# The ramp of a one-core attention and adapter kernel: small loads, first splits and first matmuls in another order

## Chip, cores and metric

One core of one Trainium2 chip. The metric is the device time of one launch in microseconds; lower is better. All times below are microseconds unless marked ns.

## What is computed

The reference, cut to what matters (16 batches of 256 tokens, 128 features, 8 heads of 16, 8 adapters picked from 32):

```python
x = layernorm(x)                                  # for both branches, x itself is kept for the sum
# attention branch, H = 8, dk = 16
xn = layernorm(x) * gamma + beta
q, k = heads(xn @ Wq + bq), heads(xn @ Wk + bk)
v = (xn @ Wv + bv).reshape(B, S, H, D).transpose(0, 2, 1, 3)
p = softmax(einsum('bhsd,bhtd->bhst', q, k) / sqrt(dk))
att = einsum('bhst,bhtd->bhsd', p, v)
att = att.reshape(S, B, D, H).sum(axis=-1).reshape(B, S, D)
# adapter branch
ffn = einsum('k,kod,bsd->bso', weights, W[ids], x) + einsum('k,ko->o', weights, b[ids])
out = x_in + att + ffn
```

The sum over the last axis after the reshape lets the kernel sum groups of columns of Wv beforehand, so that the values of a head have 16 columns.

## The kernel before

The work runs batch by batch, each engine with its own hand-written order; semaphores tie the orders together. For a batch n the steps are:

- Statistics of the tokens on VectorE (`tile_sums`, `tile_means`, lines 643 to 654), square roots on ScalarE for the first three groups (`roots`, 497), normalised tokens z on VectorE for batches in `EARLY_Z` (0, 1, 3, 4) and on GpSimd for the others (`normalize`, 699 and 365). The tokens come in five loads (`STATS`, 199), of 1, 2, 4, 3 and 6 batches at 128 KB each.
- TensorE transposes z (`transposes`, 962, into the bank zt_ps), ScalarE copies it to SBUF (`tokens`, 547), TensorE projects it to queries and keys (`queries_keys`, 978, f32, each matmul shown as two), ScalarE adds the bias (`queries_keys`, 553).
- Queries and keys are split into three bf16 parts (high, middle, low). The high part is ScalarE's; the rest is VectorE's for batches below `EARLY_SPLIT`, here batch 0 alone, out of PSUM (`split`, 712), and GpSimd's for the others, which needs an f32 copy that ScalarE writes besides (`split`, 374; lines 564 and 565).
- SyncE writes the parts to DRAM (`write_parts`, 253) and reads them back in another layout as a stack of 96 rows (`read_stack`, 272; three reads, for batch 0 three for each half of the heads).
- TensorE computes the scores of a head into max_ps (`score`, 905), VectorE takes the row maxima (`maximum`, 736). A score waits for the maximum two before it, since there are two banks. After eight heads the maxima are transposed (`maxima`, 972), ScalarE writes their high part, VectorE the low one, and SyncE copies both as two more rows into the stack (`write_rows`, 292).
- TensorE computes the scores again with these rows (`shifted`, 918), which gives scores less their maxima, ScalarE takes the exponential (`exponential`, 539), TensorE multiplies with the values (`product`, 944), VectorE and GpSimd finish (`attended`, `divide`, `mixture`, `add_tokens`).

Once for all batches: the bias in the order of the heads needs the columns of bq and bk (`bias_in_order_of_heads` and `biases`); the adapters are mixed to one matrix by eight matmuls (`mixing`, 897), with tiles that SyncE (0 to 5) and ScalarE (6 and 7) fetch (`load_adapters`, 238; each fetch reads an index into a register first); the columns of Wv are summed by eight matmuls with the identity (`value_weights`, 880), into a bank shared with exp_ps[1]; the output's bias comes from `mixed_biases` (889 and 529). `keep_warm(count)` (863) issues matmuls of 512 columns over zeros whose result nobody reads.

The orders stand at the ends of the engine functions: SyncE from 307, GpSimd from 458, ScalarE from 586, VectorE from 801, TensorE from 1006. The first 12 scores come before the main loop; inside the loop, step (i, u) issues the scores ahead, then the shifted score of batch i, head u (1042 to 1058). All SyncE transfers use one hardware queue, ScalarE's another. PSUM is fully used: a bank taken for something early must be free of its later use.

## Time and profile before

| | us |
|---|---|
| median of 3 runs | 171.19 |
| lowest, highest | 169.94, 171.43 |
| the profiled execution | 170.94 |
| its span on the core | 169.1 |
| TensorE busy in the span | 149.5 (88%) |
| VectorE busy | 126.1 (75%) |
| ScalarE busy | 114.0 (67%) |
| GpSimd busy | 108.6 (64%) |

Times in the rows further down count from the start of the span. PE is TensorE, PEld its weight loads, DVE VectorE, ACT ScalarE, POOL GpSimd; a q behind the name is the engine's sequencer, as where it issues DMAs (SPq, ACTq). A bracket at the end of a row is the engine's idle time ahead of the instruction and what ended it. "issue" is time in which the engine waited for nothing that the profile shows. L741 is line 741. A row with x4 merges four instructions.

### The profile page before, as it was taken

How to read it: one execution, taken by the hardware profiler on the slowest of the kernel's cores; microseconds unless marked ns; L12 is line 12 of the kernel's file. 1: busy time of each engine (PE TensorE's matmuls, PEld its weight loads, DVE VectorE, ACT ScalarE, POOL GpSimd, SP SyncE). 2: the span in 40 equal slices, each digit the busy share in tenths (PEclk: the TensorE clock that was granted, in tenths of full speed). 3: DMA queues.
4: the chain of work that ended last, by engine and by line, in shares of the span. 5: the costliest groups of instructions: out<-in, count | busy, mean ns of one | idle time of the engine just before them, and what ended most of it. 6: DMA issues, size and time to landing. Idle time of an engine off the chain costs nothing.

```text
span 169.1 us, 3824 instructions
## 1 busy us (share of the span) xinstructions
PE 149.5 (88%) x1263; PEld 94.8 (56%) x1263; DVE 126.1 (75%) x320; ACT 114.0 (67%) x278; POOL 108.6 (64%) x164
## 2 busy tenths in 40 slices
PE   4788898877889798998999999999999999999770
PEld 1534785644456565746666766767664646555330
DVE  2649268579949797979686969797979889797134
ACT  3333733769467686958797978879797767568760
POOL 7055892667879587788999879797938404042240
PEclk9999999999999999999999999999999999999997
DMA  2767589949876869494949595939695939010111
GB/s 62 222 202 206 136 225 224 166 115 271 180 146 142 173 149 197 114 201 111 185 129 195 129 186 142 219 87 192 159 231 124 214 82 168 22 33 0 37 31 31
DMA packets 28769, 24.68 MB, mean 146 GB/s; under 512 B 3580, under 2 KB 25348, under 8 KB 28750
## 3 DMA queue, kind: packets, MB, share of 16 engines
q1 hardware_dynamic: 27532, 24.30, 63.1%
q10 hardware_dynamic: 1186, 0.14, 0.5%
q8 instruction: 10, 0.16, 0.5%
q14 instruction: 9, 0.07, 0.2%
q0 software_dynamic: 32, 0.00, 0.0%
HBM read 15.87 MB, written 8.39 MB: 143 GB/s over the span
## 4 chain that ended last, share of the span: by engine, by line
PE 45%; issue 16%; POOL 14%; DVE 10%; DMA 7%; ACT 4%; ACTq 1%; POOLq 1%; SPq 0%; DVEq 0%
PE max_ps L914 10%; PE out_ps L957 8%; PE qk_ps L989 7%; PE exp_ps L935 7%; DVE nmax L741 6%; DMA stack<-nmax_low 4%; PE vy_ps L1002 3%; POOL result L397 3%; DMA bqk_col<-in_L_attn_bk_dram 3%; POOL normed L389 2%; POOL summed L406 2%; PE exp_ps L885 2%; PE vy_ps L989 2%; PE zt_ps L968 2%; ACT qk L565 2%
## 5 line engine op out<-in xcount | busy, mean ns | idle before, releaser
L741 DVE TENSOR_REDUCE nmax<-max_ps 128x2 f32<-128x512 f32 x128 | 81.7, 673 | 14.1 <-PE max_ps L914 13.9
L544 ACT ACTIVATE probs<-exp_ps 128x512 f32<-128x512 f32 x122 | 69.6, 594 | 24.1 <-PE exp_ps L935 22.7
L914 PE MATMUL max_ps<-stack 96*128 96x256 bf16 x256 | 49.3, 275 | 5.6 <-DVE nmax L741 5.0
L935 PE MATMUL exp_ps<-stack 98*128 98x256 bf16 x244 | 46.5, 272 | 2.2 <-DMA stack<-nmax_low 2.0
L914 PEld LDWEIGHTS max_ps<-stack 96*128 96x128 bf16 x256 | 19.3, 97 | 30.6 <-DVE nmax L741 13.1
L957 PE MATMUL out_ps<-probs,values 128*32 128x256 f32 x496 | 33.2, 385 | 0.0
L380 POOL TENSOR_TENSOR rest<-qk,parts 128x512 f32<-128x512 f32 x15 | 17.4, 1159 | 18.6 <-ACT parts L566 18.6
L935 PEld LDWEIGHTS exp_ps<-stack 98*128 98x128 bf16 x244 | 23.1, 98 | 8.0 <-DMA stack<-nmax_low 3.3
L389 POOL TENSOR_TENSOR normed<-att,rden 128x256 f32<-128x256 f32 x15 | 9.3, 620 | 23.0 <-DVE rden L799 23.0
L957 PEld LDWEIGHTS out_ps<-probs,values 128*32 128x32 f32 x496 | 13.0, 109 | 11.8 <-issue 4.0
L792 DVE STREAM_TRANSPOSE att<-out_ps 128x512 f32<-128x512 f32 x15 | 10.7, 717 | 11.8 <-PE out_ps L957 11.8
L371 POOL TENSOR_SCALAR z<-x_flat,mean_var,rstd 128x128 f32<-128x128 f32 x24 | 18.9, 797 | 0.1
L384 POOL TENSOR_TENSOR parts<-rest,parts 128x512 bf16<-128x512 f32 x15 | 17.4, 1159 | 1.2
L1002 PE MATMUL vy_ps<-w_vy,zt_sb 128*128 128x256 f32 x64 | 16.6, 381 | 0.5 <-DVE adapters L761 0.5
L565 ACT ACTIVATE qk<-qk_ps,bias_qk 128x256 f32<-128x256 f32 x26 | 12.4, 479 | 4.1 <-PE qk_ps L989 4.1
L566 ACT ACTIVATE parts<-qk_ps,bias_qk 128x256 bf16<-128x256 f32 x28 | 13.3, 478 | 2.2 <-PE qk_ps L989 2.2
L1002 PEld LDWEIGHTS vy_ps<-w_vy,zt_sb 128*128 128x128 f32 x64 | 10.8, 189 | 1.9 <-issue 0.7
L397 POOL TENSOR_TENSOR result<-normed,summed 128x256 f32<-128x256 f32 x15 | 10.9, 725 | 1.2
L406 POOL TENSOR_TENSOR summed<-adapters,x_flat 128x256 f32<-128x256 f32 x16 | 11.6, 727 | 0.0
L551 ACT ACTIVATE zt_sb<-zt_ps 128x256 f32<-128x256 f32 x16 | 6.2, 388 | 6.9 <-PE zt_ps L968 4.9
L865 PE MATMUL max_ps<-zeros,ident_bf 128*128 128x512 bf16 x19 | 8.4, 563 | 2.1 <-POOL ident_bf L352 2.1
L761 DVE SCALAR_TENSOR_TENSOR adapters<-vy_ps,ratio,out_bias 128x128 f32<-128x128 f32 x32 | 9.5, 332 | 0.6 <-ACT values L582 0.6
(108 smaller groups left out, 156.1 us busy)
## 6 DMA issues: line engine op xcount, KB each, us to landing
parts_dram<-parts SPq DMA_DIRECT2D x15, 384.0 KB, 5.3
stack<-parts_dram SPq DMA_DIRECT2D x15, 384.0 KB, 4.7
stack<-parts_dram SPq DMA_DIRECT2D x15, 256.0 KB, 5.4
stack<-parts_dram SPq DMA_DIRECT2D x17, 128.0 KB, 5.6
out_dram<-result SPq DMA_DIRECT2D x15, 128.0 KB, 4.5
x_flat<-in_L_attn_x_dram SPq DMA_DIRECT2D x1, 768.0 KB, 6.3
x_flat<-in_L_attn_x_dram SPq DMA_DIRECT2D x1, 512.0 KB, 7.4
wv_sb<-in_L_attn_Wv_dram SPq DMA_DIRECT2D x1, 512.0 KB, 8.1
```

The source lines that it names most:

```text
L371: pool.tensor_scalar(z[:, n % 4, t, :], x_sb[:, tile, :], mean_var[:, tile * 2:tile * 2 + 1], rstd[:, 1, tile:tile + 1], ALU.subtract, ALU ...
L380: pool.tensor_tensor(rest_n, qk_n, high, ALU.subtract).then_inc(split_late, 1)
L384: pool.tensor_tensor(low, rest_n, middle, ALU.subtract).then_inc(split_late, 1)
L397: pool.tensor_tensor(result[:, n % 2, :, :].rearrange("p t d -> p (t d)"), normed[:, n % 2, :, :].rearrange("p t d -> p (t d)"), summed[:, ...
L544: nc.scalar.activation(probs[:, u, :, :], shifted_bank(n * H + u)[:, :, :], ACT.Exp, scale=SCALE)\
L565: nc.scalar.activation(qk32[:, n % PARTS, side, :], made, ACT.Identity, bias=bias)
L741: nc.vector.tensor_reduce(nmax[:, n % 2, u * TT:(u + 1) * TT], max_ps[u % 2][:, :, :], AX.X, ALU.max, negate=True).then_inc(max_done, 1)
L914: last = nc.tensor.matmul(max_ps[u % 2][:, t, :], stack[0:STACK, s, 0, u, t * P:(t + 1) * P], stack[0:STACK, s, 1, u, :], start=True, stop ...
L935: last = nc.tensor.matmul(shifted_bank(m)[:, t, :], stack[:, s, 1, u, t * P:(t + 1) * P], stack[:, s, 0, u, :], start=True, stop=True)
L957: last = nc.tensor.matmul(out_half(n, group)[j * A:(j + 1) * A, :], values[:, n % VALUES, t, u, :], probs[:, u, t, :], start=(t == 0), sto ...
L989: last = nc.tensor.matmul(qk_bank(n)[:, side, :], w[:, :], zt_sb[:, n % TOKENS, :], start=True, stop=True)
L1002: last = nc.tensor.matmul(vy_ps[:, t, :], zt_sb[:, n % TOKENS, t * P:(t + 1) * P], w_vy[:, :], start=True, stop=True)
```

## The change

- SyncE: the columns of bq and bk are loaded here, behind Wk, and no longer by ScalarE. Adapters 4 and 5 are fetched behind the write of batch 0. The second half of batch 0 is read behind the write of batch 1. The last token load stands ahead of the write of batch 3.
- ScalarE: the loads of mix_col and bv_sb, the last adapter, the bias operands and the mixed adapters' copy come later.
- `EARLY_SPLIT` is 2: VectorE splits batch 1 too, out of PSUM. Batch 4 leaves `EARLY_Z`: GpSimd normalises it.
- VectorE: the statistics of the fourth group come behind the first eight maxima.
- TensorE: more warm-up matmuls, now into max_ps[0]; Wv's sum (now in max_ps[1], the second score waits for its copies) ahead of the mixing; the bias matmuls, projections and transposes between the first scores in a new order.

```diff
--- before.py
+++ after.py
@@ -19,7 +19,7 @@
 STACKS, SCRATCHES, TOKENS, VALUES, PARTS = 5, 8, 8, 6, 4
 
 
-EARLY_Z, EARLY_SPLIT, EARLY_QK = (0, 1, 3, 4), 1, 4
+EARLY_Z, EARLY_SPLIT, EARLY_QK = (0, 1, 3), 2, 4
 
 
 def build(nc, x, Wq, bq, Wk, bk, Wv, bv, gamma, beta, W, b, ids, weights, out):
@@ -126,7 +126,7 @@
         rstd_ps = exp_ps[0][:, 1, 0:NT]
         bits_ps = exp_ps[0][:, 1, NT:NT + ROOTS].rearrange("p (a n) -> p a n", a=2)
         rest_ps = exp_ps[1]
-        wv_ps = exp_ps[1][:, 0, 0:H * G]
+        wv_ps = max_ps[1][:, 0, 0:H * G]
 
         vbias_ps, abias_ps, adapt_ps = out_ps[:, 0:P], out_ps[:, P:2 * P], out_ps[:, 2 * P:3 * P]
         bias_heads_ps, bias_ps = out_ps[:, 3 * P:3 * P + 2], out_ps[:, 3 * P + 2:3 * P + 4]
@@ -269,7 +269,7 @@
                     split_done(sp, n, 3)
                     sp.dma_start(kept, made).then_inc(parts_stored[n % PARTS], 16)
 
-            def read_stack(n):
+            def read_stack(n, lo=0, hi=H):
                 if n >= B:
                     return
                 s = n % STACKS
@@ -279,15 +279,14 @@
                 sp.wait_ge(parts_stored[n % PARTS], 16 * (n // PARTS + 1))
 
 
-                for heads in ((range(0, HALF), range(HALF, H)) if n == 0 else (range(0, H),)):
-                    row, lo, hi = 0, heads.start, heads.stop
-                    for count in (3, 2, 1):
-                        sp.dma_start(
-                            stack[row:row + count * DK, s, :, lo:hi, :].rearrange("r a h s -> r a (h s)"),
-                            scratch[n % SCRATCHES, 3 - count:3 + count, :]
-                            .rearrange("(a r) (k n) -> (r k) a n", a=2, k=DK)[:, :, lo * S:hi * S])\
-                          .then_inc(first_half if n == 0 and lo == 0 else stack_loaded[s], 16)
-                        row += count * DK
+                row = 0
+                for count in (3, 2, 1):
+                    sp.dma_start(
+                        stack[row:row + count * DK, s, :, lo:hi, :].rearrange("r a h s -> r a (h s)"),
+                        scratch[n % SCRATCHES, 3 - count:3 + count, :]
+                        .rearrange("(a r) (k n) -> (r k) a n", a=2, k=DK)[:, :, lo * S:hi * S])\
+                      .then_inc(first_half if hi < H else stack_loaded[s], 16)
+                    row += count * DK
 
             def write_rows(n):
                 s = n % STACKS
@@ -307,23 +306,27 @@
             load_tokens(0)
             sp.dma_start(wq_sb[:, :], Wq).then_inc(qk_loaded, 16)
             sp.dma_start(wk_sb[:, :], Wk).then_inc(qk_loaded, 16)
+            for side, bias in enumerate((bq, bk)):
+                sp.dma_start(bqk_col[:, side:side + 1], bias.rearrange("(p a) -> p a", a=1)).then_inc(bias_loaded, 16)
             load_tokens(1)
             load_tokens(2)
             sp.dma_start(wv_sb[:, :], Wv).then_inc(wv_loaded, 16)
-            load_adapters(sp, 0, 6)
+            load_adapters(sp, 0, 4)
             load_tokens(3)
             write_parts(0)
+            load_adapters(sp, 4, 6)
             sp.wait_ge(ones_set, 1)
             sp.dma_start(stack[STACK:ROWS, :, 1, :, :].rearrange("r s h n -> r s (h n)"), ones_bf[:, :])\
               .then_inc(ones_rows, 16)
-            read_stack(0)
+            read_stack(0, 0, HALF)
             write_parts(1)
+            read_stack(0, HALF, H)
             write_parts(2)
             read_stack(1)
             read_stack(2)
             write_rows(0)
+            load_tokens(4)
             write_parts(3)
-            load_tokens(4)
             read_stack(3)
             write_parts(4)
             for i in range(0, B + 1):
@@ -462,11 +465,11 @@
                 .then_inc(abias_loaded, 16)
             pool.wait_ge(z_early, 2 * TT)
             normalize(2)
-            split(1)
             split(2)
+            normalize(4)
             normalize(5)
+            split(3)
             normalize(6)
-            split(3)
             output_bias()
             split(4)
             variances(3)
@@ -488,8 +491,6 @@
             act.dma_start(gamma_col[:, :], gamma.rearrange("(p a) -> p a", a=1)).then_inc(qk_loaded, 16)
             act.wait_ge(ones_ready, 1)
             nc.scalar.activation(warm[:, 0:1], ones[:, 0:1], ACT.Sqrt)
-            for side, bias in enumerate((bq, bk)):
-                act.dma_start(bqk_col[:, side:side + 1], bias.rearrange("(p a) -> p a", a=1)).then_inc(bias_loaded, 16)
             act.dma_start(mix_all[:, :], weights.rearrange("(a k) -> a k", a=1).to_broadcast([P, K]))\
                .then_inc(mix_loaded, 16)
             act.dma_start(ids_col[:, :], ids.rearrange("(k a) -> k a", a=1)).then_inc(ids_loaded, 16)
@@ -523,11 +524,10 @@
                 nc.scalar.activation(w_vy[:, 0:D], wv_ps, ACT.Copy, scale=gamma_col[:, :]).then_inc(wv_summed, 1)
 
             def mixed():
-                act.wait_ge(mixed_in_psum, 1)
+                act.wait_ge(mixed_in_psum, 2)
                 nc.scalar.activation(w_vy[:, D:2 * D], adapt_ps, ACT.Copy).then_inc(mixed_in_sbuf, 1)
 
             def mixed_biases():
-                act.wait_ge(mixed_in_psum, 2)
                 nc.scalar.activation(adapter_bias[:, :], abias_ps, ACT.Copy).then_inc(mixed_in_sbuf, 1)
 
                 for t in range(TT):
@@ -585,30 +585,30 @@
 
             roots(0)
             weights_in_order()
-            act.dma_start(mix_col[:, :], weights.rearrange("(k a) -> k a", a=1)).then_inc(mix_col_loaded, 16)
-            act.dma_start(bv_sb[:, :], bv.rearrange("(n j) -> n j", j=H)).then_inc(bv_loaded, 16)
             tokens(0)
             load_adapters(act, 6, 7)
             queries_keys(0, 0)
             roots(1)
             queries_keys(0, 1)
-            load_adapters(act, 7, K)
-            bias_operands()
+            act.dma_start(mix_col[:, :], weights.rearrange("(k a) -> k a", a=1)).then_inc(mix_col_loaded, 16)
+            act.dma_start(bv_sb[:, :], bv.rearrange("(n j) -> n j", j=H)).then_inc(bv_loaded, 16)
             tokens(1)
             queries_keys(1, 0)
             queries_keys(1, 1)
+            load_adapters(act, 7, K)
             tokens(2)
-            value_biases()
+            bias_operands()
             queries_keys(2, 0)
             queries_keys(2, 1)
+            value_biases()
             roots(2)
             nc.scalar.activation(warm[:, 1:2], ones[:, 0:1], ACT.Exp)
-            mixed()
             value_weights()
             tokens(3)
             tokens(4)
             queries_keys(3, 0)
             queries_keys(3, 1)
+            mixed()
             queries_keys(4, 0)
             maxima(0)
             queries_keys(4, 1)
@@ -712,6 +712,7 @@
             def split(n):
                 low, middle, high = parts[:, n, 0:6:5, :], parts[:, n, 1:5:3, :], parts[:, n, 2:4, :]
                 dve.wait_ge(qk_in_sbuf, 2 * n + 2)
+                release(dve, split_early, 4 * n)
                 for side in range(2):
                     nc.vector.scalar_tensor_tensor(rest_ps[:, side, :], qk_bank(n)[:, side, :], bias_qk[:, side:side + 1],
                                                    parts[:, n, 2 + side, :], ALU.add, ALU.subtract).then_inc(split_early, 1)
@@ -814,19 +815,19 @@
             deviations(1)
             normalize(1)
             split(0)
+            split(1)
             value_biases()
             dve.wait_ge(x_loaded[2], 16)
             tile_statistics(*STATS[2])
             variances(2)
             deviations(2)
             normalize(3)
-            normalize(4)
             ratios()
-            dve.wait_ge(x_loaded[3], 16)
-            tile_sums(*STATS[3])
             for m in range(H):
                 maximum(m)
             maxima_low(0)
+            dve.wait_ge(x_loaded[3], 16)
+            tile_sums(*STATS[3])
             tile_means(*STATS[3])
             variances(3)
             seeds(3)
@@ -862,7 +863,7 @@
 
             def keep_warm(count):
                 for _ in range(count):
-                    nc.tensor.matmul(max_ps[1][:, :, :].rearrange("p t s -> p (t s)"), ident_bf[:, :], zeros[:, :].bitcast(BF16), start=True, stop=True,
+                    nc.tensor.matmul(max_ps[0][:, :, :].rearrange("p t s -> p (t s)"), ident_bf[:, :], zeros[:, :].bitcast(BF16), start=True, stop=True,
                                      skip_group_check=True)
 
             def bias_in_order_of_heads():
@@ -880,7 +881,6 @@
             def value_weights():
 
                 pe.wait_ge(wv_loaded, 16)
-                split_done(pe, 0, 3)
                 for j in range(H):
                     last = nc.tensor.matmul(wv_ps, ident[:, :], wv_sb[:, :].rearrange("p (n j) -> p j n", j=H)[:, j, :],
                                             start=(j == 0), stop=(j == H - 1))
@@ -905,6 +905,8 @@
             def score(m):
                 n, u = m // H, m % H
                 s = n % STACKS
+                if m == 1:
+                    pe.wait_ge(wv_summed, 2)
                 if m == 0:
                     pe.wait_ge(first_half, 16 * LOADS)
                 if u == (HALF if n == 0 else 0):
@@ -923,8 +925,6 @@
                         if n == 0:
                             pe.wait_ge(ones_rows, 16)
                     m = n * H + u
-                    if n == 0 and u == 1:
-                        pe.wait_ge(wv_summed, 2)
                     if m < LAST_HEADS + 2:
                         release(pe, exp_done, m - 1)
                     elif m < LAST_HEADS + 4:
@@ -981,8 +981,8 @@
                     pe.wait_ge(zt_in_sbuf, n + 1)
                     if n == 0:
                         pe.wait_ge(weights_ready, 2)
-                    if n == 2:
-                        split_done(pe, 0, 1)
+                    if n in (2, 3):
+                        split_done(pe, n - 2, 1)
 
                     release(pe, qk_in_sbuf, 2 * (n - 1) if n <= EARLY_QK else 2 * n)
                     for side, w in enumerate((wqg, wkg)):
@@ -1005,39 +1005,41 @@
 
             keep_warm(7)
             bias_in_order_of_heads()
+            keep_warm(1)
             transposes(0)
             biases()
             keep_warm(1)
             queries_keys(0)
-            keep_warm(4)
+            keep_warm(5)
             transposes(1)
+            keep_warm(2)
+            queries_keys(1)
             keep_warm(1)
-            queries_keys(1)
             transposes(2)
-            keep_warm(1)
+            keep_warm(2)
             queries_keys(2)
-            keep_warm(2)
+            value_weights()
             mixing()
-            value_weights()
             keep_warm(3)
             score(0)
             score(1)
             transposes(3)
             score(2)
+            mixed_biases()
             score(3)
+            queries_keys(3)
+            score(4)
             transposes(4)
-            score(4)
-            queries_keys(3)
             score(5)
-            mixed_biases()
             score(6)
             queries_keys(4)
             score(7)
             maxima(0)
+            score(8)
             values_adapters(0)
-            score(8)
+            score(9)
             transposes(5)
-            for m in range(9, FIRST_SCORES):
+            for m in range(10, FIRST_SCORES):
                 score(m)
             for i in range(0, B + 1):
                 for u in range(H):
```

## Rows read from the trace of the kernel before

**Rows 1.** Page, busy time of each engine, share of the span.

```profile
PE 149.5 (88%) x1263; PEld 94.8 (56%) x1263; DVE 126.1 (75%) x320; ACT 114.0 (67%) x278; POOL 108.6 (64%) x164
```

**Rows 2.** Busy us by stretches: length, PE, PEld, DVE, ACT, POOL, clock, DMA, GB/s.

```profile
45.00:50.00 5.00, 3.66 (x34) 2.04 (x33) 2.67 (x5) 2.76 (x6) 4.17 (x6) 1.00 0.65 143
...
90.00:100.00 10.00, 10.00 (x93) 6.86 (x95) 8.16 (x16) 8.19 (x20) 9.13 (x13) 1.00 0.81 168
```

**Rows 3.** Chain of waits, 0 to 60 us: start, length, what.

```profile
2.66 4.35 DMA bqk_col<-in_L_attn_bk_dram
...
8.34 1.74 PE qk_ps L989 x4
...
13.53 2.09 PE vy_ps L989 x4
...
17.53 1.13 PE qk_ps L989 x4
...
20.88 3.72 PE exp_ps L885 x16
...
25.25 0.23 PE max_ps L914 x2
...
33.47 2.99 DMA stack<-nmax_low
...
36.50 0.39 PE exp_ps L935 x2
...
42.55 4.54 DMA stack<-nmax_low
...
47.14 0.39 PE exp_ps L935 x2
```

**Rows 4.** Timeline of TensorE, ramp: start, length, instruction.

```profile
5.38 0.56 PE L872 MATMUL out_ps<-beta_col,wk_sb 128*128 128x1 f32 x2
...
9.86 1.91 PE L865 MATMUL max_ps<-zeros,ident_bf 128*128 128x512 bf16 x4
12.36 0.69 PE L968 MATMUL zt_ps<-ident,z 128*128 128x128 f32 x2 [0.59 <-DVE z L703]
...
24.42 0.83 PE L865 MATMUL max_ps<-zeros,ident_bf 128*128 128x512 bf16 x3
```

**Rows 5.** Timeline of ScalarE, 4 to 8 us.

```profile
4.91 2.60 ACTq L589 DMA_DIRECT2D bv_sb<-in_L_attn_bv_dram  x1
...
7.56 0.38 ACT L551 ACTIVATE zt_sb<-zt_ps 128x256 f32<-128x256 f32 x1 [2.06 <-issue]
```

**Rows 6.** Timeline of SyncE's issues, 4 to 40 us.

```profile
4.85 7.07 SPq L242 DMA_DIRECT2D wsel<-in_L_ffn_W_dram  x6
...
17.85 2.69 SPq L285 DMA_DIRECT2D stack<-parts_dram  x6
...
35.67 0.55 SPq L251 DMA_DIRECT2D x_flat<-in_L_attn_x_dram  x1
38.36 1.26 SPq L285 DMA_DIRECT2D stack<-parts_dram  x3
```

**Rows 7.** Timeline of VectorE, 12 to 39 us.

```profile
12.23 0.87 DVE L716 SCALAR_TENSOR_TENSOR exp_ps<-qk_ps,bias_qk,parts 128x256 f32<-128x256 f32 x2
...
13.86 0.69 DVE L721 TENSOR_TENSOR parts<-exp_ps,parts 128x512 bf16<-128x512 f32 x1
...
22.70 1.26 DVE L645 BATCH_NORM_STATS2 bn<-x_flat 128x6 f32<-128x128 f32 x6
...
38.02 3.21 DVE L741 TENSOR_REDUCE nmax<-max_ps 128x2 f32<-128x512 f32 x5 [0.82 <-PE max_ps L914]
```

**Rows 8.** Timeline of GpSimd, tokens of batch 2.

```profile
13.33 1.58 POOL L371 TENSOR_SCALAR z<-x_flat,mean_var,rstd 128x128 f32<-128x128 f32 x2
```

**Rows 9.** DMA issues starting at 17.85 and at 35.67: KB, us to landing.

```profile
stack<-parts_dram SPq DMA_DIRECT2D x1, 192.0 KB, 2.9
...
x_flat<-in_L_attn_x_dram SPq DMA_DIRECT2D x1, 768.0 KB, 6.3
```

## Prediction

> **What bounds the kernel now.** I read the page first, then busy time by stretches, then the chain of waits over the first 60 us, and last the timelines of single engines. The page gives TensorE 149.5 us of 169.1 [rows 1], but that share is an average over two parts. From 90 to 100 us TensorE is busy for 10.00 of 10.00 us, while from 45 to 50 it is busy for only 3.66 [rows 2]. So behind the ramp the work of TensorE sets the end, and the change leaves that work alone: what it is worth is how much earlier the ramp hands over. I use three gates, all from the chain [rows 3]:
>
> - T0, the first score matmul: 25.25.
> - E0, the first shifted score (batch 0): 36.50, released by the low half of the row maxima, a copy issued at 33.47 that took 2.99.
> - E8, the first shifted score of batch 1: 47.14, released by the same kind of copy, issued at 42.55, 4.54 long. Everything in TensorE's order stands behind it. VectorE's next maximum does too, so a shift of E8 goes through to the end one for one.
>
> On the way to T0 the chain runs: bias columns landed 7.01 (2.66 + 4.35), projections of batch 0 at 8.34, of batch 1 from 13.53 for 2.09, of batch 2 from 17.53 for 1.13, two warm-ups and the mixing up to 20.88 (2.2 together), the sum over Wv from 20.88 for 3.72, then warm-up matmuls to 25.25 [rows 3].
>
> **The change part by part.**
>
> *Bias columns on SyncE, and ScalarE's small loads later.* In the profile TensorE ended the two bias matmuls at 5.94 (5.38 + 0.56), then idled for the bias columns, and ScalarE copied the first transposed tokens only at 7.56, because the issue of bv_sb held it from 4.91 for 2.60 [rows 4, 5]. With both gone, TensorE runs from 5.94: one warm-up (0.43 each: four started at 9.86 end at 11.77 [rows 4]), the transposes (0.69 in the row at 12.36 [rows 4]), the bias product (as the bias matmul at 5.38, 0.56 [rows 4]), another warm-up of 0.43. That is 2.1, so the projections start at about 8.0 instead of 8.34. The statistics of batches 1 and 2 wait for a token load that is now issued behind the bias columns, but ScalarE cannot serve them before it has read the first projection, which covers that. Gain 0.35. From above it is bounded by 0.8, if only the wait for the landing counted (7.01 less 5.94, less the added warm-up); from below by -0.5, if the columns land as late and the warm-up is added.
>
> The row shows the bias column on ScalarE's queue taking 4.35 us to land beside large token loads [rows 3]. The Trainium skill (DMA: Bandwidth & Descriptors, section Issuing engines are not separate DMA queues) says that all issuers share the same engines and that another issuer saves only issue time. By that rule the move alone would save nothing here, and only the place ahead of the token loads could. Without the sentences of this paragraph the sum stands.
>
> The moved bv_sb issue can stall ScalarE once more, now ahead of the second transposed tokens. Bounds: 0 (the big loads are through by then) to 2.60. I take 0, since it is now issued after about 10 us.
>
> *More warm-up matmuls.* Up to 16 us TensorE runs at its 1.2 GHz level: 512 columns take 0.43 (four from 9.86 to 11.77). Later they take 0.22 (three from 24.42 span 0.83 with the last one's tail), the 2.4 GHz level [rows 4]. The throttle row still says 1.00, so the pace of the columns is the better witness. Before the rise TensorE had pauses, 0.59 of them at 12.36 [rows 4] and the long one before the bias product. The change closes both: TensorE has work from 5.94 to 12 almost without a gap. I expect full level before the projections of batch 1. Those then cost 1.13 instead of 2.09 [rows 3]: 0.96; the transposes and warm-ups beside them give 0.3 more, against the one warm-up added. Bounds: 0 and 1.9 (also batch 0's 1.74 halved).
>
> *Batch 1 split on VectorE out of PSUM.* ScalarE writes two tiles instead of four, but fetches the last adapter there. From the end of the projections (15.62) to those of batch 2 (17.53) ScalarE's path took 1.9 [rows 3]. The four activations and the token copy lie in it, so two less are worth at most 0.7; one adapter fetch is 7.07 / 6 = 1.2 on SyncE [rows 6], less on ScalarE, where the register read runs beside a running instruction. Range -0.7 to +0.5; I take 0. VectorE takes on a split of 2.3 us (12.23 to 14.55 [rows 7]) ahead of the statistics of the next tiles. Those had slack, since ScalarE's square root came only behind batch 2's projections. GpSimd loses that split and gains one normalisation, 1.58 like the row at 13.33 [rows 8], which is no more than the split took on VectorE; it starts no later, since its mixing weights are now asked for earlier. Batch 2's tokens, ready at 14.91 on GpSimd, are now only just early enough: the transposes would want them at about 14.3. That costs no more than 0.6, hidden as long as ScalarE's 1.9 above is the longer way.
>
> *Wv's sum, mixing and two warm-ups.* The sum and the mixing change places, the same work both ways, and the two warm-ups behind batch 2's projections, 2 x 0.22 = 0.43 [rows 4], now stand before them, where TensorE waited anyway. Gain 0.43.
>
> Sum to T0: 0.35 + 0.96 + 0.3 + 0.43 = 2.0, so T0 at about 23.2. Is the first half of batch 0 there? Its reads were issued from 17.85 [rows 6] and took 2.9 each [rows 9]; with three issues in 1.3 the last lands 3.9 behind the first. Now two adapter fetches (2.4) and the ones stand between the last write and the reads, but they fill the wait for that write, which itself is issued earlier. I expect the reads again at about 17.9, so landed at 21.8: 1.4 us of cover. Beyond that, each us that they slip would move T0.
>
> *Behind T0: statistics after the maxima.* The 1.26 us of sums of the row at 22.70 moves from VectorE's idle time to a place ahead of the ninth maximum [rows 7]. TensorE issues E0 behind the 13th score, which waits for the 11th maximum, so E0 comes up to 1.3 later after T0. VectorE had 0.82 of idle time behind E0 [rows 7], and it stands idle again before E8, so of this nothing reaches E8 unless the copies of E8 come sooner than before. Between 0 and 1.3; I take 0 on its own.
>
> *Token load ahead of batch 3's write.* Before, the write of batch 3 went out right behind the copy of 33.47, the 768 KB token load after it at 35.67, and the read back at 38.36, which waited for the write [rows 3, 6]: the load filled the time from write to read. Now the load goes first (6.3 us to landing [rows 9]), then write, then read, then the write of batch 4, and only then the copies that release E8. The bytes ahead of these copies are the same; added is the gap while SyncE waits for the write's landing. Against it, the load can start as soon as the queue has drained. Bounds: 0, and 6.4 (R3 below). I take 0.7, nearer to 0, because bytes are most of it.
>
> Net: 2.0 - 0.7 = 1.3 to the better. The profiled execution took 170.94 us, of which 169.1 are span; that is 0.25 under the median of 171.19. So 170.94 - 1.3 = 169.6.
>
> **The rivals.**
>
> *R1, the level does not rise in time.* If TensorE goes to 2.4 GHz no earlier than before, 1.26 of the gain is gone, and the added warm-ups cost their slow 0.43 where they bind. 2.0 - 1.26 = 0.7, less 0.7 for the copies: 170.9, no change. For it: the engine was busy from 8.34 to 11.77 without a rise [rows 3, 4]. Against it: those pauses are now closed. The Trainium skill (TensorE: Matmul & The Clock Gate, Part 1) has it that sustained activity releases the throttle and that the moment varies from run to run. By that rule both this rival and the forecast occur, in different executions.
>
> *R2, the transfers fall better.* The copies of E8 land as before relative to T0 (cost 0), and T0 gains 2.5, because batch 0's projections gain the 0.8 of the bound. 170.94 - 2.5 = 168.4.
>
> *R3, slower: the token load in front of batch 3.* If the write gets going only once the load is through, the load costs most of its length. Counted from T0: the load is issued at 8.9 (right behind the copy, 33.47 + 0.6) and lands 6.3 later at 15.2 [rows 9]. The write needed at most 4.3 from there to the read (38.36 less 34.1): 19.5. From that read to E8 it was 8.8, in which the old load still ran for 3.6 (35.67 + 6.3 = 42.0): so 5.2 to 8.8, and E8 at 24.7 to 28.3 where it was at 47.14 - 25.25 = 21.9. The price is 2.8 to 6.4; I take 3.5, near the low end, since the write is queued before the load ends. It decides against the change from where it exceeds the 2.0 won at T0: 170.94 - 2.0 + 3.5 = 172.4. For it: the copy at 42.55 already took 4.54 against 2.99 of the one at 33.47, so this queue is full there. Against it: the queue moves several transfers side by side.
>
> **How the numbers follow.** Forecast 0.50, R1 0.20, R2 0.18, R3 0.12. A measurement of this kernel tells about 1% from no change, so faster means below 169.5 and slower above 172.9. The forecast lies next to the border, a little under half of it on the fast side: faster 0.24 + 0.18 from R2 + 0.02 from R1 = 0.44. Slower is R3's upper part (0.06) and a stall of ScalarE on bv_sb together with R1 (0.03): 0.09. The rest, 0.47, is no change. The range leaves the outer parts of R2 and R3 out: 167.9 to 172.0.
>
> **What would show it.** Projections of batch 0 starting near 8.0; the projections of batch 1 at 1.1 to 1.3 instead of 2.09; T0 near 23.2; E0 12 to 12.6 behind T0 instead of 11.25; E8 22 to 23.2 behind T0 instead of 21.9. Behind E8 the two traces should run in parallel to the end. I would be wrong if E8 sits more than 24 behind T0 (R3), if batch 1's projections still take 2 us (R1), if ScalarE is held by the issue of bv_sb, or if the lead at E8 does not reach the end.

## The result, and the profile after

The changed kernel takes 172.36 us in the median (170.36 to 176.01, 20 executions), the kernel before 170.53 on the same chips (169.41 to 171.57, 20). The ratio is 1.0079, 95% interval 1.0052 to 1.0106: slower by a little under 1%, where 1.3 us of gain were forecast, and 172.36 lies above the range as well. (Here and below medians are over all executions, while ratios and intervals leave out those more than 1.5% above the fastest of their kernel, 7 of the 20 here.) Every ratio is to the kernel before on the same chip, so the price of a part is read from the ratios.

The profiled execution after took 171.21 us, span 169.4, against 170.94 and 169.1 before. So it is one of the better ones of its kernel, 1.15 under the median; the profile of before lies 0.4 from its median. The trace shows where the gain went; the rest of the loss is only seen in the experiments.

The page of after, busy time (as [rows 1]):

```profile
PE 148.7 (88%) x1266; PEld 94.9 (56%) x1266; DVE 127.8 (75%) x322; ACT 113.0 (67%) x276; POOL 107.1 (63%) x163
```

TensorE is 0.8 us less busy than before; only the ramp changed. Two stretches of after (as [rows 2]):

```profile
45.00:50.00 5.00, 3.75 (x36) 2.13 (x34) 2.72 (x6) 2.70 (x6) 4.05 (x6) 1.00 0.70 157
90.00:100.00 10.00, 10.00 (x94) 6.88 (x95) 8.11 (x16) 8.13 (x20) 9.12 (x13) 1.00 0.77 168
```

From 45 to 50 TensorE is busy for 3.75 us (3.66 before), from 90 to 100 for all of it, as before. The chain of waits of after, 0 to 60 us (as [rows 3]):

```profile
2.69 5.20 DMA bqk_col<-in_L_attn_bk_dram
...
9.22 1.71 PE qk_ps L989 x4
...
14.38 1.02 PE vy_ps L989 x4
...
17.13 1.13 PE qk_ps L989 x4
18.26 3.72 PE max_ps L885 x16
21.98 1.79 PE out_ps L901 x16
23.77 0.65 PE max_ps L866 x3
24.41 0.23 PE max_ps L916 x2
...
42.70 4.46 DMA stack<-nmax_low
...
47.20 0.39 PE exp_ps L935 x2
```

T0 is 24.41, 0.84 earlier than before. E0 is 36.65 (below). E8 is 47.20, which is 0.06 *later* than before. So the whole lead is lost between T0 and E8: that distance grew from 21.9 to 22.8. In this execution all of it is lost ahead of E0: from T0 to E0 it is 12.24 (11.25 before), from E0 to E8 10.55 (10.64 before). Behind E8 the traces run in parallel but for 0.2 us, lost between 122 and 164 us.

The timeline of TensorE after, in pieces (as [rows 4]):

```profile
8.22 0.55 PE L879 MATMUL out_ps<-bias_heads,to_rows 128*128 128x2 f32 x2 [1.40 <-DVE bias_heads L726]
...
9.02 1.06 PE L989 MATMUL qk_ps<-zt_sb,wqg 128*128 128x256 f32 x2
...
14.26 0.70 PE L989 MATMUL vy_ps<-zt_sb,wqg 128*128 128x256 f32 x2
...
36.65 0.39 PE L935 MATMUL exp_ps<-stack 98*128 98x256 bf16 x2
```

TensorE still waits for the bias columns, 1.40 us. But the 2.4 GHz level is there before batch 1's projections: 0.70 for the two matmuls at 14.26, where those at 9.02 took 1.06.

VectorE after, the wait for the bias columns and the statistics of batches 1 and 2 (as [rows 7]):

```profile
7.91 0.16 DVE L726 TENSOR_TENSOR bias_heads<-out_ps,bqk_col 128x2 f32<-128x2 f32 x1 [2.31 <-DMA bqk_col<-in_L_attn_bk_dram]
9.38 0.87 DVE L645 BATCH_NORM_STATS2 bn<-x_flat 128x6 f32<-128x128 f32 x4 [1.30 <-DMA x_flat<-in_L_attn_x_dram]
```

The columns came at 7.89 (7.01 before), and the token load queued behind them at 9.38; before, VectorE took these statistics at 7.11 without a wait.

SyncE's issues after (as [rows 6]):

```profile
32.54 0.58 SPq L297 DMA_DIRECT2D stack<-nmax_low  x1
33.16 0.58 SPq L251 DMA_DIRECT2D x_flat<-in_L_attn_x_dram  x1
33.79 1.46 SPq L270 DMA_DIRECT2D parts_dram<-parts  x1
39.87 1.26 SPq L284 DMA_DIRECT2D stack<-parts_dram  x3
41.17 0.43 SPq L270 DMA_DIRECT2D parts_dram<-parts  x1
41.74 0.51 SPq L294 DMA_DIRECT2D stack<-nmax_high  x1
42.70 0.50 SPq L297 DMA_DIRECT2D stack<-nmax_low  x1
```

Batch 0's low copy goes out 0.93 earlier than before (32.54 against 33.47), yet batch 3 is read back 1.51 later (39.87 against 38.36): it waits for batch 3's write, which stands behind the 768 KB load. The low copy of batch 1, which releases E8, is issued at 42.70 against 42.55, and took 4.46 against 4.54.

In this execution the late read did not hold that copy's issue. VectorE had the low rows only then:

```profile
42.40 0.27 DVE L748 TENSOR_TENSOR nmax_low<-zt_ps,nmax_high 16x128 bf16<-16x128 f32 x1
```

The copy goes out 6.05 behind E0, exactly as before (42.55 - 36.50). So what reached E8 here is the delay of E0, that is, the late statistics on VectorE.

### The profile page after: what moved, and what is told of

Its sections match the earlier page's. It is cut to its first block, busy times and chain, and to the rows that moved or that the text cites. A ratio compares the mean times of both kernels' runs of the same rounds, so it can differ in the third digit from the quotient of the medians.

```text
span 169.4 us, 3830 instructions
## 1 busy us (share of the span) xinstructions
PE 148.7 (88%) x1266; PEld 94.9 (56%) x1266; DVE 127.8 (75%) x322; ACT 113.0 (67%) x276; POOL 107.1 (63%) x163
## 4 chain that ended last, share of the span: by engine, by line
PE 45%; issue 16%; POOL 14%; DVE 12%; DMA 6%; ACT 3%; SPq 1%; POOLq 1%; ACTq 0%; DVEq 0%
PE max_ps L916 10%; PE out_ps L957 8%; PE qk_ps L989 7%; PE exp_ps L935 7%; DVE nmax L742 7%; DMA bqk_col<-in_L_attn_bk_dram 3%; PE vy_ps L1002 3%; DMA stack<-nmax_low 3%; POOL result L400 3%; POOL normed L392 2%; POOL summed L409 2%; PE max_ps L866 2%; PE max_ps L885 2%; PE zt_ps L968 1%; POOL rest L383 1%
## 5 line engine op out<-in xcount | busy, mean ns | idle before, releaser
L383 POOL TENSOR_TENSOR rest<-qk,parts 128x512 f32<-128x512 f32 x14 | 16.2, 1159 | 21.9 <-ACT parts L566 21.9
L935 PEld LDWEIGHTS exp_ps<-stack 98*128 98x128 bf16 x244 | 23.2, 98 | 7.9 <-DMA stack<-nmax_low 3.1
L392 POOL TENSOR_TENSOR normed<-att,rden 128x256 f32<-128x256 f32 x15 | 9.3, 620 | 23.2 <-DVE rden L800 23.2
L374 POOL TENSOR_SCALAR z<-x_flat,mean_var,rstd 128x128 f32<-128x128 f32 x26 | 20.5, 796 | 3.5 <-DVE z L703 3.5
L387 POOL TENSOR_TENSOR parts<-rest,parts 128x512 bf16<-128x512 f32 x14 | 16.2, 1157 | 1.1
L866 PE MATMUL max_ps<-zeros,ident_bf 128*128 128x512 bf16 x22 | 9.3, 545 | 2.1 <-POOL ident_bf L355 2.1
```

The source lines that it names most:

```text
L374: pool.tensor_scalar(z[:, n % 4, t, :], x_sb[:, tile, :], mean_var[:, tile * 2:tile * 2 + 1], rstd[:, 1, tile:tile + 1], ALU.subtract, ALU ...
L383: pool.tensor_tensor(rest_n, qk_n, high, ALU.subtract).then_inc(split_late, 1)
L387: pool.tensor_tensor(low, rest_n, middle, ALU.subtract).then_inc(split_late, 1)
L935: last = nc.tensor.matmul(shifted_bank(m)[:, t, :], stack[:, s, 1, u, t * P:(t + 1) * P], stack[:, s, 0, u, :], start=True, stop=True)
```

## The experiments

The theory was that R3's mechanism costs more than T0 gains. The rivals: the bias columns on SyncE, the late statistics, the level of TensorE, and the split on VectorE. T0, E8 and the read-back of batch 3 are read from each profile.

**First round: the change with one part undone, or all three.** a1 puts the bias columns back on ScalarE:

```diff
-            for side, bias in enumerate((bq, bk)):
-                sp.dma_start(bqk_col[:, side:side + 1], ...)
...
             nc.scalar.activation(warm[:, 0:1], ones[:, 0:1], ACT.Sqrt)
+            for side, bias in enumerate((bq, bk)):
+                act.dma_start(bqk_col[:, side:side + 1], ...)
```

> The changed kernel, with the loads of the bias columns issued by ScalarE again. In the changed kernel they took 5.20 us from their issue at 2.69 and VectorE used them at 7.91, against 7.03 before, and the next token load was used at 9.38 instead of 7.11. Theory 1 (the columns ahead of the tokens on SyncE's queue are what ate the gain of the ramp): bias heads at 7.0 or earlier, projections of batch 0 at 8.3, T0 at 23.6 instead of 24.41, and the median 0.5 to 0.9 under the changed kernel's. Rival (what binds lies behind T0): T0 moves, the time stays within 0.3.

a2 puts the load behind batch 3's write, as before:

```diff
-            load_tokens(4)
             write_parts(3)
+            load_tokens(4)
```

> The changed kernel, with the last token load behind the write of batch 3 again. Theory (my rival R3: the load in front makes the copies of E8 late, more in some executions than in the profiled one): E8 less T0 falls from 22.8 to 22, the median falls by 0.8 to 1.5, and the executions of 173 to 176 us disappear. Rival (the order costs nothing, the copy at 42.70 is bound by VectorE's issue of the low maxima): time within 0.3 of the changed kernel, spread as wide.

a3 takes the fourth group's sums ahead of the first maxima, as before:

```diff
+            dve.wait_ge(x_loaded[3], 16)
+            tile_sums(*STATS[3])
             for m in range(H):
                 maximum(m)
             maxima_low(0)
-            dve.wait_ge(x_loaded[3], 16)
-            tile_sums(*STATS[3])
```

> The changed kernel, with the statistics of the fourth group ahead of the first maximum again. Theory (E0 is now bound by VectorE): E0 less T0 falls from 12.4 to 11.3, and with it E8 by up to 0.8, the time by the same. The statistics would wait for the token load issued at 9.68, which has landed by then. Rival (E8 is bound by the transfers, so E0 is slack): E0 moves by 1.1, E8 by less than 0.2, time the same.

a4 undoes all three; the rest of the change stays.

> All three of the above undone together, so that of the change there remain the split on VectorE, the warm-ups, the order of the matmuls, the adapters' place and the divided read. If the three costs add and my sum was otherwise right, T0 at 23.6, E0 at 34.9, E8 at 45.5, time 1.3 to 1.8 under the kernel before. If the remaining parts hold the loss, the time stays above the kernel before.

b1 is the reverse of a2, the kernel before with only the load moved:

```diff
+            load_tokens(4)
             write_parts(3)
-            load_tokens(4)
```

> The kernel before, with one edit of the change alone: the last token load ahead of the write of batch 3. Theory (this order alone makes the loss and the spread): the read of batch 3 is issued at 40.5 to 41 instead of 38.36, E8 comes at 48 or later instead of 47.14, TensorE idles 2 us or more ahead of it, the median is 1.2 to 2.5 over the kernel before, and single executions are 2 more, because TensorE falls to its 1.2 GHz level in that wait. Rival (it costs only together with the earlier T0 of the change): within 0.5 of the kernel before.

b2 is the change with the edits of a2 and a3 (of the three parts only the bias columns remain), b3 with those of a1 and a2 (only the late statistics remain).

> The changed kernel with the token load and the statistics put back, so that of the three only the bias columns on SyncE remain. Beside the kernel with all three back (169.04) it prices the columns. Theory (they are worth the 0.9 of their later landing at every gate): bias heads at 7.9, T0 0.9 later than with all three back, median 169.9. Rival (later gates hide it): 169.2.

> The changed kernel with the token load and the bias columns put back, so that of the three only the late statistics remain. Theory (1.1 us at E0, partly absorbed before E8): E0 at 36.1, E8 0.3 to 0.8 later than the 45.76 of the kernel with all three back, median 169.4 to 169.8. Rival (nothing of it is absorbed): median 170.1.

Measured ("three parts" are load first, bias columns on SyncE, late statistics; T0 and E8 from the profiles):

```
kernel   of the three parts it has   median us (n)  ratio to before [95%]     T0     E8    E8-T0  of it E0-T0
before   none (nor the rest)          170.53 (20)   1                        25.25  47.14  21.9   11.3
after    all                          172.36 (20)   1.0079 [1.0052, 1.0106]  24.41  47.20  22.8   12.2
a1       load, statistics             172.34 (6)    1.0119 [1.0060, 1.0178]  24.21  48.27  24.1   12.2
a3       load, bias                   173.78 (6)    1.0134 [1.0054, 1.0214]  25.09  48.51  23.4   11.5
a2       bias, statistics             170.57 (12)   1.0003 [0.9970, 1.0036]  24.49  46.22  21.7   12.3
b2       bias                         170.17 (12)   0.9979 [0.9944, 1.0014]  23.85  45.33  21.5   11.2
b3       statistics                   170.70 (12)   1.0023 [0.9990, 1.0056]  23.84  46.55  22.7   12.2
a4       none                         169.04 (12)   0.9923 [0.9888, 0.9959]  23.55  45.76  22.2   11.5
b1       load (nothing else changed)  175.14 (6)    1.0257 [1.0186, 1.0329]  25.73  49.54  23.8   11.4
```

What follows. The four kernels with the load in front are the only ones whose interval lies above 1. Taking it back alone is worth 0.76% or 1.3 us (1.0079 to 1.0003, the intervals apart; 1.8 in the medians), and putting it in alone costs 2.6% or 4.4 us (b1, n = 6). In between it cost 1.6 (b3 to a1) and 2.6 (b2 to a3; 3.6 in the medians). The rest of the change without the three parts is a gain of 1.3 us (a4; 1.5 in the medians). Undoing the bias columns or the statistics while the load stands in front (a1, a3) brings nothing, as their rivals have it. With the load behind, the statistics cost 1.7 (a4 to b3, more than theory or rival allowed) and the bias columns 1.0 (a4 to b2, the intervals overlap a little), but both together 1.4 (a4 to a2). So these two seem not to add, which is only just clear of the noise; they delay the same gates.

The load is not the whole loss, then. The three parts together cost 1.56% or 2.7 us (a4 to after). Undoing the load gives back 1.3 of them and ends at the time of before; the other 1.4 are the bias columns and the late statistics. No run has the load alone on top of a4, so its price there is not known.

How the load does it: SyncE's issues in b1:

```profile
34.58 1.65 SPq L251 DMA_DIRECT2D x_flat<-in_L_attn_x_dram  x1
36.27 0.75 SPq L270 DMA_DIRECT2D parts_dram<-parts  x1
42.27 1.26 SPq L285 DMA_DIRECT2D stack<-parts_dram  x3
43.58 0.42 SPq L270 DMA_DIRECT2D parts_dram<-parts  x1
44.06 0.54 SPq L295 DMA_DIRECT2D stack<-nmax_high  x1
44.64 0.59 SPq L298 DMA_DIRECT2D stack<-nmax_low  x1
```

and in a2:

```profile
33.60 0.38 SPq L270 DMA_DIRECT2D parts_dram<-parts  x1
34.02 0.54 SPq L251 DMA_DIRECT2D x_flat<-in_L_attn_x_dram  x1
36.86 1.26 SPq L284 DMA_DIRECT2D stack<-parts_dram  x3
```

And what the DMA issues in the same stretch took to land (KB, us to landing), in after:

```profile
x_flat<-in_L_attn_x_dram SPq DMA_DIRECT2D x1, 768.0 KB, 5.6
parts_dram<-parts SPq DMA_DIRECT2D x1, 384.0 KB, 6.1
```

and in a2:

```profile
x_flat<-in_L_attn_x_dram SPq DMA_DIRECT2D x1, 768.0 KB, 6.3
parts_dram<-parts SPq DMA_DIRECT2D x1, 384.0 KB, 3.2
```

With the write first (a2), it lands in 3.2 us and the read-back goes out 3.3 behind its issue (3.4 in a4, 4.3 before), while the load runs beside it. With the load in front (after) the same write needs 6.1: issued at 33.79 it lands at 39.9, 1.1 behind the load (33.16 + 5.6), and 1.0 to 1.1 behind it in every kernel here with the load in front. The read-back goes out 6.7 us behind the load's issue in after, 7.2 in a3, 7.5 in a1, 7.7 in b1. Behind the read stand batch 4's write and the copies. In b1 the queue held the low copy back: VectorE had the rows ready at 43.13, and the copy went out at 44.64.

```profile
42.86 0.27 DVE L747 TENSOR_TENSOR nmax_low<-zt_ps,nmax_high 16x128 bf16<-16x128 f32 x1
```

In a3 it was held for 0.8 us, in e3 (below) for 0.7. In the profiles of after, a1 and c1 (below) the copy left as soon as VectorE had the rows, and the order shows only in its landing: 4.5, 4.4 and 4.1 us, against 3.0 in a2, 2.3 in b3 and 2.5 in a4. Before and b2, with the load behind, have 4.5 and 4.2 as well, so this part is less sure. The chain of b1 at E8:

```profile
49.94 1.19 PE qk_ps L989 x4
51.13 0.43 PE max_ps L914 x2
51.56 0.43 PE exp_ps L935 x2
51.98 1.87 PE out_ps L957 x16
...
54.17 0.22 PE exp_ps L935 x2
```

TensorE's timeline in b1 gives the wait ahead of E8:

```profile
49.54 0.39 PE L935 MATMUL exp_ps<-stack 98*128 98x256 bf16 x2 [2.79 <-DMA stack<-nmax_low]
```

E8 is 2.40 later than before. And there is a second cost: behind a pause of 2.79 us the projections start at full pace and end slow (1.19 for four matmuls, 0.87 at the full level), the product takes 1.87 where the one of a4 took 1.00, and from 54.17 the short pairs take 0.22 again. The granted clock of the stretch says the same (columns as in [rows 2]):

```profile
50.00:54.00 4.00, 4.00 (x26) 1.80 (x25) 0.78 (x2) 2.74 (x6) 0.57 (x1) 0.57 0.98 210
```

0.57 instead of 1.00: mostly the 1.2 GHz level. PE stands at x26 there, and at x39 in the same stretch of before. From E8 to the third pair behind it (54.17) it is 4.6 us here, and 3.0 before: 1.6 lost. So 2.4 + 1.6 = 4.0, which is b1's 174.94 less 170.94. a3's profile (an execution of 173.90) has the same behind a pause of 2.28:

```profile
48.51 0.39 PE L935 MATMUL exp_ps<-stack 98*128 98x256 bf16 x2 [2.28 <-DMA stack<-nmax_low]
...
51.07 1.76 PE L957 MATMUL out_ps<-probs,values 128*32 128x256 f32 x16
```

**Is the loss then the level of TensorE?** After's own profile has no such fall, and it is one of the better executions. So a theory stood: the read comes late in every execution, and the fall behind it makes the median. c1 is the change with warm-up matmuls in the wait for E8:

```diff
                     s = n % STACKS
+                    if (n, u) == (1, 0):
+                        pe.wait_ge(exp_done, 7)
+                        for _ in range(4):
+                            nc.tensor.matmul(exp_ps[0][...], ident_bf[:, :], zeros[...], ...)
```

> The changed kernel with four warm-up matmuls (0.9 us at full level) into the free bank exp_ps[0] ahead of the wait of E8; the copies stay as late as they are. Theory (the long executions come from TensorE falling to 1.2 GHz while it waits for the copies): the median falls by 0.3 to 1 against the changed kernel's 172.36, and no execution exceeds 173.5. Rival (the long executions come from transfers that land later still): median and spread as in the changed kernel, or worse by what the warm-ups delay.

Measured: 171.79 (170.99 to 173.55, n = 6), 1.0108 [1.0047, 1.0169]. The median is 0.57 lower, as the theory had it, but the ratio is not told apart from after's 1.0079. Its profile has no fall behind E8 (granted clock 1.00 from 48 to 52), but still reads batch 3 back at 40.44 and reaches E8 at 48.13, right behind the last warm-up. It has a fall behind E0 instead, 0.58 from 36 to 40.

a1, a4 and b3 have such a stretch behind E0 too. It has a price: in these four the low copy of batch 1 goes out 7.1 to 7.4 us behind E0, in before, after, a2 and b2 6.05, because VectorE's maxima wait for slower scores. TensorE in b3:

```profile
36.07 0.38 PE L935 MATMUL exp_ps<-stack 98*128 98x256 bf16 x2
36.30 0.59 PE L989 MATMUL qk_ps<-zt_sb,wqg 128*128 128x256 f32 x2
36.73 0.94 PE L989 MATMUL qk_ps<-zt_sb,wkg 128*128 128x256 f32 x2
37.46 0.63 PE L916 MATMUL max_ps<-stack 96*128 96x256 bf16 x2
...
40.58 0.39 PE L916 MATMUL max_ps<-stack 96*128 96x256 bf16 x2
```

The same pair of projection matmuls takes 0.59 and then 0.94; the level is back at 40.6. Ahead of it TensorE waited from score to score, 1.12 us the longest in that stretch. So three kernels got warm-ups there as well, e3 (the change) in both places:

```diff
+            def keep_level(count):
+                pe.wait_ge(split_early, 8)
+                for _ in range(count):
+                    nc.tensor.matmul(exp_ps[1][...], ident_bf[:, :], zeros[...], ...)
...
+            keep_level(3)
             for m in range(10, FIRST_SCORES):
                 score(m)
+                keep_level(1)
```

> The changed kernel with the five warm-ups ahead of E0 and six (1.3 us) ahead of the wait of E8; the token load stays in front of the write of batch 3. Theory (the loss of this order is the later copies, 1 to 1.5 us, plus falls of the level behind the wait): without falls the median is 171.0 to 171.5 instead of 172.36 and nothing exceeds 172.5. Rival (the falls are rare, the whole loss is late copies): 172.0 or more.

Measured: 173.04 (172.10 to 173.96, n = 6), 1.0137 [1.0084, 1.0190]. TensorE in e3 at E8:

```profile
47.04 1.24 PE L932 MATMUL exp_ps<-zeros,ident_bf 128*128 128x512 bf16 x5
49.06 0.39 PE L946 MATMUL exp_ps<-stack 98*128 98x256 bf16 x2 [0.78 <-DMA stack<-nmax_low]
...
50.69 1.07 PE L968 MATMUL out_ps<-probs,values 128*32 128x256 f32 x16
```

The product at 50.69 takes 1.07: the level held through. Still E8 is at 49.06, batch 3's read at 41.74 (7.9 behind the load's issue), and the time is no better. The theory fell. The fall behind E8 is real and costs 1.6 us where it occurs (b1), but with the level kept in both places the kernel is still as slow as after: the late read and copies remain. That they come later in most executions of after than in its one profile is inferred from the other kernels with the load in front, and not shown.

a4 with the same warm-ups ahead of E0 (e1) asks whether the fall there costs:

> The kernel with the three parts back, and five warm-up matmuls (0.22 each at full level) into the idle bank exp_ps[1] in the stretch ahead of E0, where TensorE waits for VectorE. In that kernel's profile TensorE ran from 35.4 to 38.9 at its 1.2 GHz level. Theory (falls of the level in the thin stretch make a part of the spread): every execution keeps the level, median 168.3 to 168.8 against 169.04, spread under 1. Rival (the level does not depend on this): same median and spread, or slower by up to the 0.5 that the warm-ups delay.

169.30 (168.48 to 170.22, n = 12), 0.9914 [0.9885, 0.9943]: the level behind E0 held in its profile, and the time is a4's. What the kept level gives there, the wait for the copies takes: its profile has 0.80 us of idle time ahead of E8. (Its projections of batch 1 ran at the 1.2 GHz level and T0 is 24.54, so the two profiles differ in more than this.)

**A smaller load.** If the length of the load is what matters, pieces should help wherever it stands. d1 is a4 with the 768 KB in three loads of four tiles, each waited for by the statistics that use it:

```diff
+            def load_last(i):
+                lo = STATS[4][0] + 4 * i
+                sp.dma_start(x_sb[:, lo:lo + 4, :], x_tiles[:, lo:lo + 4, :]).then_inc(x_last[i], 16)
...
             write_parts(3)
-            load_tokens(4)
+            load_last(0)
             read_stack(3)
...
                     write_rows(i + 1)
+                if i < 2:
+                    load_last(i + 1)
```

> The kernel with the three parts back (169.04), and its last token load of 768 KB cut into three of 256 KB, the second and third issued behind the row copies of batches 1 and 2. Theory (the bytes ahead of the copies still cost there): low rows of batch 1 land 1 us sooner; E8 is then bound by VectorE and TensorE, so it comes 0 to 0.4 sooner, and the median is 168.6 to 169.0. Rival (nothing waits for the copies any more at E8 in that kernel, and the later pieces now collide with the copies of batches 2 and 3): same time or up to 0.5 slower.

169.10 (167.45 to 170.78, n = 12), 0.9891 [0.9845, 0.9938]. d4 is the kernel before with the same three pieces:

> The kernel before, with its last token load cut into three pieces of 256 KB, the second and third behind the row copies of batches 1 and 2. In the kernel before TensorE waited 0.99 for the copy that released E8. Theory (bytes ahead of this copy set it): the copy takes about 3 instead of 4.54, E8 at 46.2, median 169.5 to 169.9. Rival: the pieces only move the wait to the copies of batches 2 and 3, same time as before.

170.90 (168.89 to 171.85, n = 12), 1.0009 [0.9961, 1.0056]. The profiles show the effect (E8 at 44.19 in d1, 20.4 behind T0, the least of all; in d4 at 46.15, 1.0 earlier than before), the medians do not: neither is told apart from the kernel that it stands on. With the write first, the load's length hardly costs any more.

e2 joins d1 with e1's warm-ups, as the candidate for the best:

> The same warm-ups in the kernel with the three parts back and the last load in three pieces (profiled execution 167.99, median 169.1, 167.45 to 170.78). Theory: the long executions of that kernel are falls of the level, so the median comes to 167.8 to 168.3. Rival: they are late transfers, median stays at 169.

168.41 (167.87 to 169.79, n = 6), 0.9879 [0.9830, 0.9928], between the theory's 168.3 and the rival's 169: the lowest median of all, and with the change's own 1.0079 apart from it by 2%. From a4 and d1 the intervals don't separate it.

**Two steps of the prediction by themselves.** d2 is a4 with before's counts of warm-ups:

```diff
             bias_in_order_of_heads()
-            keep_warm(1)
             transposes(0)
...
-            keep_warm(5)
+            keep_warm(4)
             transposes(1)
-            keep_warm(2)
-            queries_keys(1)
             keep_warm(1)
+            queries_keys(1)
             transposes(2)
-            keep_warm(2)
+            keep_warm(1)
```

> The kernel with the three parts back, with the warm-up matmuls in the numbers of the kernel before (one fewer in five places). Theory (they are what brings TensorE to 2.4 GHz before the projections of batch 1): those take 2.0 again instead of 1.02, T0 comes 0.5 to 0.9 later, median 169.5 to 170.0. Rival (the rise comes at a moment that the warm-ups do not move): same time within 0.3, or faster by the 0.4 that they take.

169.98 (168.04 to 171.14, n = 12), 0.9930 [0.9886, 0.9974]. The median lies in the theory's range, but the ratio is a4's 0.9923 again. In its profile batch 1's projections run at the full level without the added warm-ups:

```profile
13.49 0.70 PE L989 MATMUL vy_ps<-zt_sb,wqg 128*128 128x256 f32 x2 [0.26 <-ACT zt_sb L551]
```

So this run gives the added warm-ups no share in the gain. They may help in other executions; the interval (0.5%, 0.8 us) leaves room for it.

d3 is a4 with GpSimd splitting batch 1 and VectorE normalising batch 4, as before, in the orders and waits that go with it:

```diff
-EARLY_Z, EARLY_SPLIT, EARLY_QK = (0, 1, 3), 2, 4
+EARLY_Z, EARLY_SPLIT, EARLY_QK = (0, 1, 3, 4), 1, 4
```

> The kernel with the three parts back, with the second batch split by GpSimd again and batch 4 normalised by VectorE. Theory (my value of 0 for this part): ScalarE writes four tiles again, T0 0 to 0.7 later, the write of batch 2 later by the 3 us that GpSimd needs for batch 1, which has cover, median within 0.5 of 169.04. Rival (the split on VectorE is what makes room on GpSimd for everything behind): 170 or more.

169.28 (167.93 to 171.13, n = 12), 0.9918 [0.9876, 0.9959], T0 23.53 against 23.55: the value of 0 for this part stands.

## Why the prediction was wrong

Three terms of the sum failed: the token load, the bias columns and the statistics. The first is the one on the token load ahead of batch 3's write: "Bounds: 0, and 6.4 (R3 below). I take 0.7, nearer to 0, because bytes are most of it." By the ratios it measured 1.3 us on the change, and 4.4 on the kernel before. The bytes ahead of the copies are indeed the same, but the order is not a matter of bytes: the read-back waits for the write's landing, and the write of 384 KB lands only about when the 768 KB ahead of it do. What fills the time from write to read when it is queued behind, is added to it when it is queued in front. R3 had this mechanism, with its place and its sign; I gave it 0.12 and priced it at 3.5 (the runs 1.3 to 4.4). What spoke for it was in the rows: the copy at 42.55, 4.54 long against 2.99. What spoke against it, that "the queue moves several transfers side by side", rested on no row of a small transfer behind a large one. I used the landing times of [rows 9] for R3's price, but not for its chance.

The other two weigh as much. Without its load term the sum has the kernel 2.0 us under before; a2, the change without that part, took the time of before. The bias columns were entered as a gain of 0.35 and the late statistics as 0, and together they cost 1.4 us (a4 to a2). What is left without any of the three (a4) gained 1.3, for 1.65 in the sum. In after's own profile E8 came 22.8 behind T0, within the forecast's 22 to 23.2, but that was luck: the 0.9 there came from the statistics ahead of E0 and not from the load.

By the other steps:

- *Bias columns on SyncE*, +0.35 predicted, -0.5 to 0.8 as bounds: it was -0.88, below the bound. A reading was off as well: before, TensorE was not idle from 5.94 on, it ran the transposes of batch 0 from 5.81 to 6.48, and only 0.86 ahead of 7.34 was idle. The projections of batch 0 started at 9.22 instead of 8.34, because the columns landed at 7.89. The lower bound assumed "the columns land as late"; they landed later, though they stand ahead of token loads that they stood beside before. This is no accident of one execution: VectorE used the columns at 7.91 to 8.60 in the six profiles with them on SyncE's queue, and at 6.97 to 7.35 in the eleven with them on ScalarE's. The wait that a queue's order removes is not the wait for the landing itself. The token load behind them came later as well (9.38). On ScalarE's queue again, in a1, the columns were there at 7.24 and that token load at 7.32 without a wait. ScalarE's stall, the part that I read rightly, did go: in after's timeline bv_sb is issued at 11.59 in 0.36 us.
- *Level of TensorE*: batch 1's projections 1.02 instead of 2.09, so 1.07 for a predicted 0.96; in after's profile R1 did not occur. It did in three others with the new order of TensorE: these projections took 1.97 in a1, 1.98 in b3, and 1.06 for each of their two rows in e1, whose T0 is 1.0 later than a4's. In a1 the level was up already for batch 0's projections (0.59 for two matmuls), then TensorE paused 2.12 us ahead of 12.20 and was down again (granted clock 0.60 from 12 to 16). The further 0.3 for the transposes and warm-ups did not come: from batch 0's projections to those of batch 1 it was 5.16, before 5.19. That stretch is set by the statistics and the copies of tokens, which waited for the late token load. And d2 shows that the cause I gave, the added warm-ups, is not needed.
- *Split on VectorE*: 0 predicted, and 0 it is: after has 1.73 from projections to projections and before 1.91, but a4 has 1.89 and d3, with GpSimd splitting, 1.91.
- *Wv's sum and two warm-ups*: 0.43 predicted. Behind batch 2's projections the sum now follows at once (18.26 behind 17.13 + 1.13), and what is left of the difference in T0, 0.84 + 0.88 - 0.03 - 1.07 - 0.18 = 0.44 (0.18 for the shorter way of the line above), is this term.
- *T0* so was 24.41 and not 23.2, a gain of 0.84 for 2.0. With the bias columns and the statistics back (a4) it was 1.70 in the profile: the other terms add up to nearly what was forecast.
- *Statistics behind the maxima*: "0 on its own". E0 came 12.2 behind T0 instead of 11.25, as forecast. But "of this nothing reaches E8" is wrong: from E0 to the low copy it is 6.05 us in before and after alike, so the whole 0.99 reached the copy. It is hidden only where the queue holds the copy longer: in a3 the rows were ready 0.8 before the copy went out. With the load behind the write the late statistics cost 1.7 (a4 to b3). The condition that I wrote beside it, "unless the copies of E8 come sooner than before", names only the case of the load behind the write; the one in after's own profile I overlooked.
- *E8 to the end*: the lead or lag at E8 goes through, to 0.2 us in after's profile.

Of the signs that I named, "E8 sits more than 24 behind T0" did not show in after's profile (22.8), only in a1's (24.1), where the fall of the level behind E0 made 1.3 of it (the copy went out 7.36 behind E0 instead of 6.05). One execution in the better part of its kernel's spread may hide what the median shows: after's profile has the shortest way from load to read-back, 6.7 us, of the six with the load in front (7.2 to 7.9 in the others).

Left open: why two columns of 0.5 KB each take 5.2 to 5.9 us on SyncE's queue, and hold back the token load behind them; no run changed their number or shape, or issued them there behind the tokens. Open is also what makes the executions of one kernel differ by 3 us and more (5.7 for after), and whether e2 is better than a4. The profiles show three things that vary with no edit to explain them: the landing of the columns on SyncE's queue (in a3 and e3 it is 0.6 to 0.7 later than in after, and so is T0, at 25.09), and TensorE's level ahead of T0 and behind E0. How often each occurs, single profiles do not tell.

## What to carry to other kernels

A write whose landing someone waits for goes ahead of a long load in the same queue: the load then fills the wait, while in front it is added to it, although the bytes are the same. Where a mechanism has its place, sign and price in the rows, and the one thing against it has no row of its own, it should not get a chance of an eighth. Parts of a reordering are best undone both one at a time and all together: here two harmful parts stood before the same gates and hid behind a third, and only the kernel with all three undone showed that the third was half of the loss.

## What the runs showed of the hardware that was not expected

- TensorE's level falls in the middle of the kernel. Behind a pause of 2.79 us at E8 (b1) or 2.28 (a3), the first matmuls went on at 2.4 GHz, and then the engine ran at 1.2 GHz for some 3.5 us, while it was busy without a gap (granted clock 0.57). In b3, a4, a1 and c1 it happened behind E0, where the pauses ahead were shorter (1.12 the longest in b3's). The profiles of before and after have neither. The Trainium skill (TensorE: Matmul & The Clock Gate, Part 1) says that the default state is the throttled one and that activity releases it; these traces agree in that every fall stands behind pauses.
- Two loads of 0.5 KB, the second issued at 2.64 to 2.69 in all kernels, were used at 7.91 to 8.60 when they stood on SyncE's queue ahead of the token loads (six profiles), at 6.97 to 7.35 when they stood on ScalarE's, beside them (eleven). The Trainium skill (DMA: Bandwidth & Descriptors, section Issuing engines are not separate DMA queues) says that another issuer saves only issue time. Here ScalarE's queue was the quicker place by 0.6 us at the least. The queue and the place in it changed together, so no run says which of the two it is.
- A write of 384 KB was followed by its read-back after 3.3 to 4.3 us when the 768 KB load stood behind it, and after 6.0 (b1) to 6.5 (a3) when the load stood in front.
